# One new order for all five engine programs and the PSUM bank table of an SSM-and-feed-forward block

**Profiler page.** The page is one execution under the profiler, slowest core; times in us unless marked ns, Lnnn a source line. Parts: engine busy times, 40 slices in busy tenths (PEclk is TensorE's granted clock), DMA queues, the critical chain, the costliest instruction groups (busy, mean ns, idle before and its releaser), DMA issues. The chain is left out here.

```text
span 171.8 us, 3131 instructions; the slowest of 8 cores (168.4 to 171.8 us)
## 1 busy us (share of the span) xinstructions
PE 154.6 (90%) x1042; PEld 127.1 (74%) x1042; DVE 133.3 (78%) x288; ACT 113.0 (66%) x206; POOL 102.2 (59%) x117
## 2 busy tenths in 40 slices
PE   3959999799829999986999999999999999999991
PEld 1237877578517987965889989877889998788990
DVE  1999999999999999999794899998925350643740
ACT  2249999999997977998634996580787621254200
POOL 7872400998040943957799639989899879600000
PEclk9975999999965999997599999999999999999999
DMA  6793121731457000079390360000000000000016
GB/s 132 162 284 8 3 2 4 217 137 28 101 134 165 6 0 2 4 240 205 92 228 4 104 147 0 0 2 4 0 0 4 0 0 0 0 4 0 0 56 188
DMA packets 25439, 11.45 MB, mean 67 GB/s; under 512 B 17552, under 2 KB 24144, under 8 KB 25424
## 3 DMA queue, kind: packets, MB, share of 16 engines
q1 hardware_dynamic: 23312, 11.00, 27.0%
q10 hardware_dynamic: 2112, 0.26, 1.0%
HBM read 6.53 MB, written 1.05 MB: 44 GB/s over the span
## 5 line engine op out<-in xcount | busy, mean ns | idle before, releaser
L1393 DVE SCALAR_TENSOR_TENSOR unit_sum<-hk,w,unit_sum 128x512 f32<-128x512 f32 x15 | 14.2, 947 | 5.4 <-ACT hk L729 5.3
L574 POOL TENSOR_TENSOR uz<-yw,uz 128x512 f32<-128x512 f32 x8 | 13.4, 1680 | 7.1 <-DVE yw L1221 7.1
L1564 PE MATMUL ps_a<-xrh,w_hi 128*128 128x512 f32 x28 | 12.5, 448 | 2.2 <-ACT xrh L758 1.9
L882 ACT ACT_TABLE_LOAD x11 | 14.1, 1283 | 0.2
L729 ACT ACTIVATE hk<-sf,b1s,w 128x512 f32<-128x512 f32 x16 | 12.7, 806 | 1.8 <-DVE unit_sum L1393 1.8
L964 ACT ACTIVATE gs<-ps_t 128x512 f32<-128x512 f32 x6 | 3.6, 596 | 14.1 <-PE ps_t L1572 13.2
L1565 PE MATMUL ps_a<-xrh,w_lo 128*128 128x512 f32 x28 | 11.9, 426 | 0.0
L506 POOL TENSOR_TENSOR nrm<-ssr,pos_half 128x8 f32<-128x8 f32 x2 | 3.4, 1714 | 13.3 <-ACT ssr L824 13.3
L1564 PE MATMUL ps_t<-xrh,w_hi 128*128 128x512 f32 x26 | 10.4, 399 | 0.0
L1565 PE MATMUL ps_t<-xrh,w_lo 128*128 128x512 f32 x26 | 10.2, 393 | 0.0
L1572 PE MATMUL ps_a<-xrl,w_hi 128*128 128x512 f32 x28 | 9.9, 437 | 0.0
(11 more groups left out here) (394 smaller groups left out, 529.7 us busy)
## 6 DMA issues: line engine op xcount, KB each, us to landing
rows<-wgu_t SPq DMA_DIRECT2D x1, 1408.0 KB, 6.6
rows<-x SPq DMA_DIRECT2D x4, 256.0 KB, 4.7
TFK<-wi_t SPq DMA_DIRECT2D x2, 512.0 KB, 6.2
TFK<-tf_all SPq DMA_DIRECT2D x4, 256.0 KB, 3.5
rows<-x SPq DMA_DIRECT2D x2, 512.0 KB, 4.3
wd<-wd_t SPq DMA_DIRECT2D x1, 768.0 KB, 8.0
SFK<-SF SPq DMA_DIRECT2D x12, 64.0 KB, 2.4
TFK<-tf_all SPq DMA_DIRECT2D x4, 192.0 KB, 3.4
```

What stands on the lines that cost most here:

```text
L574: pool_tt(zs[b][:, :, at], yw[:, w % 2], zs[b][:, :, at], ALU.mult).then_inc(ev["yg_done"][b], 1)
L882: nc.scalar.preload_act_table_set(TABLES[functions])
L1393: stt(unit_sum[:], hk[:, r % 2], w2[:, r:r + 1], before, ALU.mult, ALU.add).then_inc(ev["unit_added"], 1)
L1564: mm(ps[:], w_hi[:, k, at], xrh[:, k], start=(k == 0), stop=False)
```

**Starting point.**

- median of 3 runs: 173.18 us (173.0 to 173.5)
- profiled execution: 173.64 us; span of its slowest core 171.8 us
- spans of the eight cores: 168.4 to 171.8 us, granted clock 0.93 to 0.98
- TensorE busy: 154.6 us (90%), 1042 matmuls
- VectorE busy: 133.3 us (78%), 288 instructions
- ScalarE busy: 113.0 us (66%), 206 instructions, 11 of them table loads
- GpSimd busy: 102.2 us (59%), 117 instructions

**Computes.**

```python
xn = layernorm(x)                                     # x: 16 x 512 x 256
# mixer on rmsnorm(xn) * norm1_w
z, xBC, dt_raw = split(rms(xn) @ in_proj_w.T)
u, B, C = split(silu(causal_conv4(xBC) + conv_b))     # B, C are divided by their norms
dt = softplus(dt_raw + dt_bias); A = exp(A_log)
# each step of the scan over 512 tokens:
S = 1 / (1 + dt**2 * A)
w = S * (w - dt * A * ys + dt * B * u)
ys = ys + dt * w
o = einsum(ys, C)
h = xn + ((o + D * u) * silu(z)) @ out_proj_w.T
hn = rms(h) * norm2_w
attn = h + (silu(hn @ gate_w.T) * (hn @ up_w.T)) @ down_w.T
# 64 scalar nets on xn, 16 hidden units each
s = xn @ Win + bin_
ffn = (sum_h relu(s * W1 + b1) * W2 + b2) @ Wout + bout
return x + attn + ffn
```

**Patch.** The operations are the same. The lists of calls of the engines and the bank table have a new order, and the names that stand for the last projected and the last inner piece follow it. ScalarE's list has 9 calls of `table` instead of 11. The cut below has the first half of each list; the second halves are reordered in the same way, and so is the whole bank table, of which one bank is shown.

```diff
-LAST_PROJECTED = ("z0", "u1")
-LAST_INNER = "v4"
+LAST_PROJECTED = ("u0", "z0")
+LAST_INNER = "g4"
...
-    "a0": [("xrT0", 0), ("z2", 0), ("z0", 0), ("BC", 1), ("z0", 1), ("tS2", 0), ("K21", 0), ("out0", 0),
-           ("K00", 1), ("O0", 1), ("inc1", 1), ("inc2", 1), ("g2", 0), ("out1", 1), ("v1", 1), ("g4", 1),
-           ("down3", 1)],
...
+    "a0": [("xrT0", 0), ("z0", 0), ("ssq", 0), ("Bs", 0), ("Cs", 0), ("u3", 1), ("K11", 0), ("recC", 1),
+           ("tU2", 0), ("inc2", 0), ("out0", 0), ("tU1", 1), ("tS1", 1), ("inc1", 1), ("v1", 0), ("g4", 0),
+           ("hnT0", 1), ("v2", 1), ("v3", 1), ("down3", 1)],
...
@@ -622,11 +623,11 @@
 
 
             half_scales(0)
+            half_scales(1)
+            row_ratios()
             clear_outputs()
-            half_scales(1)
             clear_sources(3)
             clear_sources(2)
-            row_ratios()
             clear_sources(0)
             clear_sources(1)
             layer_norm_scales(1)
@@ -637,58 +638,58 @@
             source_features(0)
             source_products(0)
             state_sources(0)
+            source_differences(1)
             output_differences(1)
-            source_differences(1)
             norms(1)
             source_envelopes(1)
+            source_features(1)
             gate(0, 0)
-            source_features(1)
             gate(0, 1)
             source_products(1)
             gate(0, 2)
             gate(0, 3)
+            split_gate_up(0, 2)
             state_sources(1)
-            split_gate_up(0, 2)
             split_gate_up(0, 1)
             split_gate_up(0, 0)
             split_gate_up(1, 1)
             split_gate_up(1, 2)
             split_gate_up(1, 3)
             split_gate_up(0, 3)
+            hidden_scale(0)
...
@@ -982,145 +983,143 @@
             inputs(0, 1)
             high_parts(TOKENS)
             constants()
-            layer_norm(0)
             step_sizes(0)
+            high_parts(GATES)
             spreader()
             softplus(0)
-            high_parts(GATES)
+            features(0)
+            tap(0, "u3")
             tap(0, "BC")
             logarithms(0)
             table("tanh")
             tanh(0)
-            features(0)
             arctan(0)
             table("silu")
+            gate_silu(0, 2)
+            tap(0, "u1")
+            silu_bc(0)
             gate_silu(0, 1)
-            silu_bc(0)
-            gate_silu(0, 2)
+            gate_silu(0, 3)
             squares(0)
+            gate_silu(0, 0)
+            high_bc(0)
             tap(0, "u0")
-            high_bc(0)
-            tap(0, "u1")
-            tap(0, "u3")
+            inputs(1, 0)
             token_squares(0)
+            inputs(1, 1)
             tap(0, "u2")
-            gate_silu(0, 0)
-            inputs(1, 0)
-            inputs(1, 1)
-            gate_silu(0, 3)
             trig(0)
             table("log")
             source_exponentials(0)
+            step_sizes(1)
+            layer_norm(1)
+            features(1)
+            tap(1, "BC")
+            softplus(1)
             read_input(0)
             exponentials(0)
-            step_sizes(1)
-            tap(1, "BC")
-            features(1)
-            softplus(1)
+            first_sources_by_head()
+            logarithms(1)
+            state_exponentials(0)
             table("silu")
             silu_u(0)
+            silu_bc(1)
+            source_by_step(0, 0)
+            high_bc(1)
+            tap(1, "u2")
+            tap(1, "u3")
+            tokens(0, 0)
+            gate_silu(1, 3)
             gate_silu(1, 1)
-            table("log")
-            state_exponentials(0)
-            tap(1, "u2")
-            logarithms(1)
-            tap(1, "u3")
-            first_sources_by_head()
-            source_by_step(0, 0)
-            tokens(0, 0)
-            table("silu")
-            silu_bc(1)
-            gate_silu(1, 0)
-            squares(1)
-            high_bc(1)
+            gate_silu(1, 2)
             tanh(1)
-            gate_silu(1, 3)
             table("tanh")
             arctan(1)
+            squares(1)
+            read_input(1)
+            tokens(0, 1)
             source_by_step(0, 1)
-            tokens(0, 1)
-            token_squares(1)
             table("log")
             source_exponentials(1)
-            table("silu")
-            gate_silu(1, 2)
-            read_input(1)
+            token_squares(1)
+            source_by_step(0, 2)
+            table("trig")
             trig(1)
-            source_by_step(0, 2)
-            tap(1, "u0")
-            tokens(0, 2)
-            layer_norm(1)
+            layer_norm(0)
             table("log")
             exponentials(1)
+            tap(1, "u1")
+            tokens(0, 2)
             tokens(0, 3)
+            tap(1, "u0")
+            state_exponentials(1)
+            table("silu")
+            gate_silu(1, 0)
...
@@ -1432,120 +1431,120 @@
             convolution(0, "BC")
             angles(0)
             low_bc(0)
-            convolution(0, "u0", "u1")
+            low_parts(1, 0)
             low_parts(1, 1)
-            low_parts(1, 0)
             source_weights(0)
             token_norms(0)
-            scale_features(0)
+            convolution(0, "u0", "u1")
             convolution(0, "u2", "u3")
             read_side(0)
             step_inputs(1)
             time_products(0)
+            steps(1)
             time_features(0, 0)
             time_features(0, 1)
-            steps(1)
             time_features(0, 2)
             time_features(0, 3)
+            scale_features(0)
+            convolution(1, "BC")
             scale_features(1)
-            convolution(1, "BC")
             sums(1)
+            low_bc(1)
             convolution(1, "u2", "u3")
-            carried_state(0, 0)
+            mask_kernel(0, 0, 0)
             mask_kernel(0, 0, 1)
-            decayed_state(0, 1)
-            mask_kernel(0, 1, 0)
-            low_bc(1)
-            mask_kernel(0, 0, 0)
-            mask_kernel(0, 1, 1)
-            unit_biases()
             angles(1)
             source_weights(1)
+            carried_state(0, 0)
             token_norms(1)
+            mask_kernel(0, 1, 0)
+            mask_kernel(0, 1, 1)
             window(0, 0)
-            mask_kernel(0, 3, 1)
+            mask_kernel(0, 2, 1)
+            decayed_state(0, 1)
             read_side(1)
-            mask_kernel(0, 2, 0)
             carried_state(0, 1)
             time_products(1)
+            window(0, 1)
             decayed_state(0, 2)
-            window(0, 1)
-            mask_kernel(0, 2, 1)
+            mask_kernel(0, 2, 0)
             carried_state(0, 2)
+            mask_kernel(0, 3, 0)
+            unit_biases()
+            mask_kernel(0, 3, 1)
             time_features(1, 0)
-            mask_kernel(0, 3, 0)
-            window(0, 2)
             time_features(1, 1)
             time_features(1, 2)
             time_features(1, 3)
+            window(0, 2)
             window(0, 3)
...
@@ -1760,166 +1759,166 @@
             project_high(0, "dt")
             project_low(0, "dt")
             project_high(0, "BC")
+            project_high(0, "u3")
             project_low(0, "BC")
+            project_low(0, "u3")
             project_high(0, "u2")
-            project_high(0, "u3")
+            project_high(0, "u1")
+            project_low(0, "u1")
+            project_high(0, "z1")
+            project_high(0, "z0")
+            normed_rows(1, 0)
+            project_high(0, "z2")
+            project_low(0, "z2")
+            project_low(0, "z1")
             project_low(0, "u2")
-            project_high(0, "u1")
-            project_high(0, "z1")
-            project_high(0, "z2")
-            project_low(0, "u3")
-            normed_rows(1, 0)
+            project_low(0, "z0")
+            project_high(0, "z3")
+            project_low(0, "z3")
             project_high(0, "u0")
-            project_low(0, "z1")
-            project_low(0, "u1")
-            project_low(0, "z2")
-            project_high(0, "z3")
+            spread_ratio(0)
             project_low(0, "u0")
+            normed_rows(1, 1)
             token_squares(0)
-            project_low(0, "z3")
-            project_high(0, "z0")
-            project_low(0, "z0")
-            normed_rows(1, 1)
+            spread_rows(0, "Bs")
+            project_high(1, "dt")
             project_high(1, "BC")
-            project_high(1, "dt")
-            spread_rows(0, "Bs")
             spread_rows(0, "Cs")
-            spread_ratio(0)
+            project_low(1, "dt")
             project_low(1, "BC")
-            project_low(1, "dt")
+            project_high(1, "z3")
+            read_norms(0)
+            project_high(1, "u2")
+            project_high(1, "u3")
+            project_high(1, "u1")
+            project_low(1, "u2")
+            project_high(1, "z2")
             project_high(1, "z1")
-            read_norms(0)
```

(330 more changed lines are left out.)

**Outcome.** Run time went up by 8.2%.

The new kernel takes 188.02 us (median of 4 runs, 187.49 to 189.44) where the kernel before takes 173.09 us (4 runs, 172.89 to 173.5): a ratio of 1.0819, 95% interval 1.0764 to 1.0874.

What follows compares the result with a forecast made beforehand. VectorE and ScalarE were taken to bound 20 to 60 us, TensorE from 80 us on. Of up to 3.2 + 3.4 = 6.6 us, about 2.6 us was kept: 173.2 - 2.6 = 170.6 us, range 167.0 to 175.0 us.

Steps and rivals of the forecast that it cites:

- TensorE is full from 80 us on, VectorE and ScalarE are full from 20 to 60 us: VectorE and ScalarE bound 20 to 60 us (19.5 and 19.8 of 20 us busy at first), TensorE everything from 80 us.
- The state exponentials come sooner, without two table loads, and most of the 3.2 us hole goes: Ahead of 50.2 us: state exponentials before silu of u, 2.6 us of loads gone, most of TensorE's 3.2 us hole removed.
- Behind a hole the granted clock falls, 40 to 60 and 80 to 100 us pay for it: TensorE's clock after holes: 0.83 at 40 to 60 us loses 3.4 us, 0.85 at 80 to 100 us loses 3.0.
- 2.6 us stay: Net gain kept for the kernel, out of up to 6.6 us from hole and clock: 173.2 - 2.6 = 170.6 us.
- The way to slower that was named: VectorE or ScalarE answers TensorE late: new 1.5 us hole plus 1.0 us clock, 175.7 us; slower by over 0.3% 0.31.

**Why the prediction was wrong.**

The prediction was 170.6 us (167.0 to 175.0), a little faster, and the new kernel takes 188.02 us against 173.09 us, ratio 1.0819 (1.0764 to 1.0874).

**The main cause, which the prediction did not have.** On two to eight of the cores the granted clock of TensorE goes from 1.00 to 0.81, at about 15 us in one profiled execution and 16 us in the other, and does not rise above 0.81 again before 172 us. (Dips to 0.50 come on both kinds of core: about 12.5 us in all on core 7 and 13 us on core 3, which stayed free of the 0.81.) Of the 96 spans of cores in 12 executions of the new kernel, 48 had a mean clock of 0.84 or less and took 181.7 to 187.6 us; the other 48 took 166.0 to 171.1 us. The time is that of the slowest core. In the profiled execution TensorE is busy 170.44 us on core 7 and 148.31 us on core 1, 22.1 us apart for the same matmuls, of which 19.7 us reach the span (185.7 against 166.0 us). In 41 executions of the kernel before no core had a mean clock under 0.93.

**What brings it is the head of GpSimd's list.** With only those calls put back, so that clearing the features stands again among the scales of the first rows, the new order took 172.33 us against 173.21, with the low clock in 1 of 10 executions instead of 12 of 12; with only those calls moved, the old order took 185.03 us, with the low clock in 3 of 4 instead of none of 19. With the clearing behind them VectorE normalises its four tiles of rows in 0.40 us each, where one of them took 2.06 us before, and TensorE begins its first projections sooner (on core 7 at 9.89 us instead of 11.92) and at a clock of 1.00 instead of about 0.50, both times out of an idle 0.74 us. With all lists new and TensorE alone held back at its third transpose until GpSimd had cleared the output features, the clock was at 0.50 in that stretch, no core went to 0.81, and the kernel took 174.01 us.

**What of that start counts stays open.** My own theory, that only the 0.50 at the start keeps the 0.81 away, fell: with one product of zeros (0.81 us) just ahead of the first projection the clock stayed at 1.00 on every core at the start, no core in six executions went to 0.81, and the kernel took 171.68 us against 173.15, where the unedited new kernel took 187.67 us on the same chip. Nor is it the time at which a core starts that the product changes: with that product the eight cores began their projections at 9.98 to 11.43 us (mean 10.62), without it at 9.69 to 11.11 us (mean 10.59), and the two cores that went to 0.81 there were neither the first nor the last to start (one profiled execution of each). The step out of idle is not it either: with a product of zeros and then an idle 1.44 us or more ahead of a later start, at full clock on five of the eight cores, it took 171.87 us and no core went to 0.81 in four executions. What TensorE runs between the warm-up and the projections is left, and how the starts of the cores lie to one another, which no profile here shows; why a product of zeros helps stays open. The Trainium skill, TensorE: Matmul & The Clock Gate, section "Seeing it yourself", describes a peak-current limit that takes a die to 13/16 of the clock once three of its cores run dense matmuls, holds it while the load lasts, and does not arise from all-zero operands. The trace agrees with the level (0.81), with the holding, and with a start in dense matmuls. It differs on two points: here the limit often took one pair of cores and left the other pair of the die alone, and the kernel before, with the same matmuls on all eight cores, stayed free of it.

**"TensorE is full from 80 us on, VectorE and ScalarE are full from 20 to 60 us."** Right, and it fits that the loss passes nearly whole into the time: TensorE has few holes behind 60 us that could take it up.

**"The state exponentials come sooner, without two table loads, and most of the 3.2 us hole goes."** Right in kind, and smaller than said. On a core that stayed free of the 0.81 the exponentials began at 45.79 us instead of 47.66, and the 3.21 us hole became one of 1.12 us; but a new hole of 1.55 us stands just ahead of it, behind VectorE's scaling of features. The exponentials gained 1.87 us and not the 2.6 us of the two loads: ScalarE now stood idle for 2.44 us at 41.3 us, waiting for VectorE.

**"Behind a hole the granted clock falls, 40 to 60 and 80 to 100 us pay for it."** Half right. On core 1 the clock of 40 to 60 us is 0.91 before and after, and that of 80 to 100 us went from 0.91 to 1.00 with its 1.52 us hole gone. The step that failed is taking this as the only way in which the clock moves: the fall that decided the time, from 1.00 to 0.81 at about 15 us, came inside a busy stretch (TensorE of core 7 had no hole from 10 to 16 us).

**"2.6 us stay."** With the low clock kept away and TensorE not held back the new order is worth 0.9 to 2.1 us: 172.33 against 173.21 us with the old head, and with zeros ahead of the projections 171.87 and 171.68 against 173.15 us and 171.26 against 173.33 us. The term was too large by half a microsecond or more. How much of it comes from the smaller hole and how much from the rest of the order no run tells apart.

**The way to slower that was named,** one more hole and some low clock for 175.7 us, did not happen. On core 1 TensorE's longest holes behind 60 us were 0.55 and 0.41 us instead of 1.52 and 0.86 us, and the loss came without any hole.

**What to carry to other kernels.**

Look at every core's span and clock before any row: when half of the cores gain and the others lose 8 to 9%, the order of the work is not itself what is slow. A list that looks like mere house-keeping (clearing buffers) can set when TensorE starts its first dense stretch on all cores at once, so change the head of a kernel alone and time it over several executions, as one profile may show the good state by luck (174.22 us among three of 185). If a lasting clock near 0.81 appears, a product of zeros ahead of the first dense stretch is a cheap thing to try: 0.81 us of it turned 187.67 into 171.68 us here.

**What the runs showed of the hardware that was not expected.**

- The granted clock has a third level, 0.81, besides 0.50 (1.2 GHz) and 1.00 (2.4 GHz). It also fell to 0.50 from there (20.5 to about 23.9 us on core 7) and went back to 0.81, not to 1.00.
- It takes cores in pairs: in all 12 executions of the new kernel the cores 0 and 1, 2 and 3, 4 and 5, 6 and 7 were either both low or both not, once with all eight low (187.76 us), three times with one pair alone (188.29, 187.65 and 187.24 us). The same holds for the five executions of other kernels above that had a low core.
- Whether it comes is partly chance: 12 of 12 executions of the new kernel had it, 3 of 4 of the old order with the new head, 1 of 10 of the new order with the old head, and 1 of 11 of the old order with zeros in its first gap.
- A clearing on GpSimd held a VectorE operation of 0.40 us for 2.06 us. Not every VectorE operation is held: at 12.69 us on core 7 of the kernel before, splitting off the low weights took 0.74 us beside another clearing (11.51 to 13.34 us), as long as the same operation took at 18.3 to 19.8 us, where nothing was cleared.
